# A two-layer field interaction kernel: two groups of exponentials added on GpSimd, four groups summed on TensorE

## What was changed

TensorE sums four operands a half instead of five: the groups 0, 1, 2 of `E` and a new buffer `E34`, into which GpSimd adds the groups 3 and 4. The chunks are made in the order 3, 4, 0, 1, 2, so that the groups to be added come first, and the PSUM banks are dealt out anew. GpSimd does one addition between its two weightings, and the other between product and shift of the next arguments. The copy of `psZ` moves from ScalarE to VectorE; the exponential of layer 0 and the q casts move to the head of the half on ScalarE; the row sums of layer 0 move ahead of the q differences on VectorE; the last chunks of a tile, with their layer 0 products and the last spread, are reordered on TensorE (the loop is turned, so that they end the tile before). `spread` waits for the parts of the reciprocal one at a time.

```diff
+FA_ORDER = (3, 4, 0, 1, 2)
+ARG_BANK = [0, 1, 2, 1, 0, 2, 1, 0, 1, 2]
+ARG_BACK = [3, 3, 3, 2, 4, 3, 3, 3, 2, 4]
...
+        E34 = sb("E34", [P, 2, GU * G])
...
             # sums, on TensorE
-                for fa in range(FA):
+                for fa in range(4):
+                    if fa == 3:
+                        pe.wait_ge(pair_done, i + 1)
                     for ul in range(GU):
-                        mm = nc.tensor.matmul(psS[32 * ul:32 * ul + 32, 0:G], ones_f[:, h], E[:, e, fa, ul * G:(ul + 1) * G],
-                                              start=h == 0 and fa == 0, stop=h == 1 and fa == FA - 1, skip_group_check=True)
+                        x = E[:, e, fa, ul * G:(ul + 1) * G] if fa < 3 else E34[:, h, ul * G:(ul + 1) * G]
+                        mm = nc.tensor.matmul(psS[32 * ul:32 * ul + 32, 0:G], ones_f[:, h], x,
+                                              start=h == 0 and fa == 0, stop=h == 1 and fa == 3, skip_group_check=True)
...
             # spread, on TensorE
-                pe.wait_ge(part_step, 4 * (t + 1))
...
+                for n in range(3):
+                    if h == 0 and p == 0:
+                        pe.wait_ge(part_step, 4 * t + (1, 3, 4)[n])
+                    for j in range(2):
...
             # TensorE's body: the end of the second half, one turn later in the loop
+                    def last_chunks():
+                        chunks(7)
+                        if live(T):
+                            l0_product(T, 9, 11)
+                        if live(t - 1):
+                            spread(t - 1, 1, 1)
+                        chunks(8)
+                        if live(T):
+                            l0_product(T, 11, NCH0)
+                        chunks(9)
...
             # TensorE's body, first half
                             l0_transpose(T, 2)
+                        chunks(7)
+                        if live(T):
                             l0_transpose(T, 3)
-                        chunks(7)
...
             # ScalarE's body
+                    if h == 1 and live(t + 4):
+                        exp0(t + 4, s)
+                    if h == 1 and live(t + 2):
+                        q_cast(t + 2, s, 1)
                     chunks(0, 1, 2)
...
-                        if live(t - 2):
-                            z_copy(t - 2, s)
...
             # GpSimd
+            def pair_sum(t, h, e):
+                i = 2 * t + h
+                pool.wait_ge(exp_done, CHUNKS * i + 4)
+                if pos(i - 1):
+                    pool.wait_ge(sum_done, i - 1)
+                nc.gpsimd.tensor_tensor(E34[:, h], E[:, e, 3], E[:, e, 4], ALU.add).then_inc(pair_done, 1)
...
+                if s == 1 and live(t + 3):
+                    a_rows(t + 3, 2)
+                if live(t + 4):
+                    weight0(t + 4, s)
+                if live(t):
+                    pair_sum(t, 1, 2 * s + 1)
+                if live(t + 4):
+                    values0(t + 4, s)
                 if s == 0 and live(t + 4):
                     a_rows(t + 4, 1)
-                if live(t + 4):
-                    weight0(t + 4, s)
-                if s == 0 and live(t + 4):
-                    a_rows(t + 4, 2)
                 if live(t + 5):
-                    args0(t + 5, 1 - s)
+                    args0_product(t + 5, 1 - s)
+                if live(t + 1):
+                    pair_sum(t + 1, 0, 2 * (1 - s))
+                if live(t + 5):
+                    args0_shift(t + 5, 1 - s)
...
             # VectorE's body
+                if live(t - 2):
+                    z_copy(t - 2, s)
+                if r:
                     normalise(t - 1, 0, 0, 2 * (1 - s))
                     normalise(t - 1, 0, 1, 2 * (1 - s))
...
+                if live(t + 4):
+                    sum0_of(t + 4, s)
                 if live(t + 2):
                     q_stage(t + 2, s, 2)
                 if live(t + 4):
-                    sum0_of(t + 4, s)
                     recip0(t + 4)
```

More of the change, by code:

```diff
@@ L29 @@
 CHUNKS = FA * 2
-ARG_BANK = [0, 1, 2, 0, 1, 2, 0, 1, 2, 1]
-ARG_BACK = [4, 2, 4, 3, 3, 3, 3, 3, 3, 2]
+FA_ORDER = (3, 4, 0, 1, 2)
+ARG_BANK = [0, 1, 2, 1, 0, 2, 1, 0, 1, 2]
+ARG_BACK = [3, 3, 3, 2, 4, 3, 3, 3, 2, 4]
 Q_STEPS, Q_CASTS = 5, 4
@@ L137, in cin_kernel @@
         exp_done = sem("exp_done")
+        pair_done = sem("pair_done")
         sum_done = sem("sum_done")
@@ L170, in cin_kernel, with turned_tiles_of @@
         block = ctx.enter_context(nc.Block())
+        def turned_tiles_of(engine, body, between):
+            body(FIRST, FIRST % 2, 0)
+            for t in range(FIRST, LOOP0):
+                body(t, t % 2, 1)
+                between(t)
+                body(t + 1, (t + 1) % 2, 0)
+            with engine.Fori(LOOP0 // 2, LOOP1 // 2) as pair:
+                for s in range(2):
+                    body(pair * 2 + s, s, 1)
+                    body(pair * 2 + s + 1, 1 - s, 0)
+            for t in range(LOOP1, END):
+                body(t, t % 2, 1)
+                between(t)
+                if t + 1 < END:
+                    body(t + 1, (t + 1) % 2, 0)
         def tiles_of(engine, body, between=None):
@@ L312, in arg_chunk @@
             def arg_chunk(n, c, h, s):
-                fa, a = divmod(c, 2)
+                fa, a = FA_ORDER[c // 2], c % 2
                 bank = ARG_BANK[c]
@@ L341, in spread @@
                 i = 2 * t + h
-                pe.wait_ge(part_step, 4 * (t + 1))
                 if pos(2 * i + p):
                     pe.wait_ge(norm_done, 2 * i + p)
-                for j in range(2):
-                    for n in range(3):
+                for n in range(3):
+                    if h == 0 and p == 0:
+                        pe.wait_ge(part_step, 4 * t + (1, 3, 4)[n])
+                    for j in range(2):
                         mm = nc.tensor.matmul(psB[:, j * G:(j + 1) * G], bck[:, h, 2 * p + j, :], r_part[:, n, :],
-                                              start=n == 0, stop=n == 2)
+                                              start=n == 0 and j == 0, stop=n == 2, skip_group_check=True)
                 mm.then_inc(spread_done, 1)
@@ L397, in _, with body @@
             s_of = [0]
-            def body(t, s):
+            def body(t, s, end):
                 T = t + 3
@@ L409, in chunks @@
                                 arg_chunk(n, c, h, s)
+                    def last_chunks():
[8 more added lines that the diff above has]
+                        chunks(9)
+                    if h == end == 1:
+                        last_chunks()
+                    if end:
+                        continue
                     if h == 0 and live(t):
@@ L454, in body @@
                             l0_product(T, 7, 9)
[L455 to L463, removed]
             def between(t):
@@ L467, in between @@
                     pe.wait_ge(loaded, 16 * N_CONST)
-                if t == 0:
+                if t == -1:
                     pe.wait_ge(bck_ready, 1)
-            tiles_of(pe, body, between)
+            turned_tiles_of(pe, body, between)
             zb = E[:].rearrange("p (n s) a g -> p n (s a g)", n=2)
             pe.wait_ge(loaded_cw1, 48)
+            pe.wait_ge(z_copied, TILES)
             for n in range(B // P):
@@ L507, in exps @@
                         act.wait_ge(z_done, n - 3)
-                    nc.scalar.activation(E[:, e, c // 2, (c % 2) * 2 * G:(c % 2 + 1) * 2 * G], psA[:, ARG_BANK[c], 0:2 * G],
+                    nc.scalar.activation(E[:, e, FA_ORDER[c // 2], (c % 2) * 2 * G:(c % 2 + 1) * 2 * G], psA[:, ARG_BANK[c], 0:2 * G],
                                          ACT.Exp).then_inc(exp_done, 1)
@@ L550, in a_casts @@
                 nc.scalar.copy(a_part[:, n], a_row[:]).then_inc(a_cast, 1)
[L552 to L557, removed]
             def body(t, s):
@@ L582, in body @@
                         chunks(7)
-                        if live(t - 2):
-                            z_copy(t - 2, s)
+                        if s == 1 and live(t + 3):
+                            a_casts(t + 3, 1)
+                        chunks(8, 9)
+                    else:
+                        if s == 0 and live(t + 4):
+                            a_casts(t + 4, 0)
                         if s == 1 and live(t + 3):
                             a_casts(t + 3, 2)
[L587 to L590, removed]
-                        if live(t + 4):
-                            exp0(t + 4, s)
-                        if s == 0 and live(t + 4):
[L594 to L598, removed]
+                        chunks(3, 4, 5, 6, 7, 8)
                         if live(T):
@@ L631, in products0, with args0_product @@
                                         w_sb[:, 0:3 * F].rearrange("p (n f) -> p n f", n=3), ALU.mult).then_inc(small0, 1)
-            def args0(T, s):
+            def args0_product(T, s):
                 pool.wait_ge(small0, T + 1)
@@ L639, in args0, with args0_shift @@
```

(11 more changed lines are left out.)

## The computation

```python
for wq, wk, wv, cw in params:
    x0_wk = inputs * wk
    x0_wv = inputs * wv
    xi_wq = res * wq
    phi = jnp.einsum('bfk,bgk->bkfg', x0_wk, xi_wq)
    alpha = jax.nn.softmax(phi, axis=2)            # over the 40 fields f
    x = alpha * jnp.transpose(x0_wv, (0, 2, 1))[:, :, :, None]
    x = x.reshape(Bb, Kk, -1)
    out = jnp.einsum('bkc,cj->bjk', x, cw[0])
    outs.append(out)
    res = out
cat = jnp.concatenate(outs, axis=1)
return cat.sum(axis=-1)                            # sum over k
```

## Where the time went without the edit

| | |
|---|---|
| time, median of 3 runs | 2842.98 us (2840.89 to 2847.33) |
| the profiled execution | 2851.44 us, span 2849.5 us |
| PE busy (share of the span) | 2702.4 us (95%) |
| DVE busy | 2107.5 us (74%) |
| POOL busy | 1899.0 us (67%) |
| ACT busy | 1877.5 us (66%) |
| from 200 to 2600 us of the span: PE, DVE, POOL, ACT busy | 2363.13, 1916.93, 1750.60, 1696.46 us of 2400 |
| granted TensorE clock from 200 to 2600 us | 1.00 |

### One profiled run, no edit

The page is one execution under the profiler, slowest core; times in us unless marked ns, Lnnn a source line. Parts: engine busy times, 40 slices in busy tenths (PEclk is TensorE's granted clock), DMA queues, the critical chain, the costliest instruction groups (busy, mean ns, idle before and its releaser), DMA issues.

```text
span 2849.5 us, 103040 instructions
## 1 busy us (share of the span) xinstructions
PE 2702.4 (95%) x34688; PEld 2206.9 (77%) x34688; DVE 2107.5 (74%) x2697; ACT 1877.5 (66%) x4353; POOL 1899.0 (67%) x1353
## 2 busy tenths in 40 slices
PE   3899999999999999999999999999999999999679
PEld 3678787878777878787787778787878787887479
DVE  4678887888777878787878778787878787876500
ACT  2677777776767676767676767676777777775322
POOL 6777777777777777777777776767676767673000
PEclk8999999999999999999999999999999999999889
DMA  5222222222222222222222222222222222223494
GB/s 155 67 57 54 54 54 55 54 54 53 56 53 54 53 55 54 57 50 57 52 59 48 60 49 60 48 61 48 61 47 61 48 61 47 60 54 85 89 168 86
DMA packets 418487, 177.96 MB, mean 62 GB/s; under 512 B 338771, under 2 KB 417683, under 8 KB 417811
## 3 DMA queue, kind: packets, MB, share of 16 engines
q1 hardware_dynamic: 418442, 177.34, 27.5%
HBM read 96.39 MB, written 80.77 MB: 62 GB/s over the span
## 4 chain that ended last, share of the span: by engine, by line
PE 80%; ACT 8%; issue 6%; SPq 2%; DMA 2%; DVE 1%; POOL 1%; ACTq 0%; DVEq 0%; POOLq 0%
PE psM L389 18%; PE psS L336 16%; PE psA L320 14%; PE psZ L362 12%; PE psB L347 8%; ACT E L508 5%; ACT y0T L519 3%; PE psZ L482 3%; PE psM L381 3%; PE psZ L367 3%; PE psM L395 2%; PE psM L492 1%; DMA cw_sb<-cw 1%; SPq L270 1%; SPq L213 1%
## 5 line engine op out<-in xcount | busy, mean ns | idle before, releaser
L508 ACT ACTIVATE E<-psA 128x400 f32<-128x400 f32 x2560 | 1174.2, 507 | 527.0 <-PE psA L320 513.0
L772 DVE TENSOR_TENSOR E<-E,psB 128x2000 f32<-128x2000 f32 x512 | 1138.3, 2223 | 360.9 <-PE psB L347 360.9
L320 PE MATMUL psA<-q_st,a_diag 128*128 128x200 bf16 x5120 | 746.7, 252 | 24.0 <-ACT E L508 13.6
L389 PE MATMUL psM<-cw_sb,y0T 124*128 124x200 f32 (+1 forms) x3328 | 732.9, 341 | 0.0
L660 POOL TENSOR_TENSOR arg<-arg,rec 128x1600 f32<-128x1600 f32 x128 | 368.5, 2879 | 452.3 <-DVE rec L733 452.3
L320 PEld LDWEIGHTS psA<-q_st,a_diag 128*128 128x128 bf16 x5120 | 510.2, 119 | 158.2 <-ACT E L508 65.4
L389 PEld LDWEIGHTS psM<-cw_sb,y0T 124*128 124x128 f32 (+1 forms) x3328 | 534.5, 192 | 0.3 <-ACT y0T L519 0.2
L336 PE MATMUL psS<-E,ones_f 128*32 128x200 f32 x10240 | 491.1, 337 | 0.1
L662 POOL TENSOR_TENSOR arg<-arg,s 128x1600 f32<-128x1600 f32 x128 | 467.4, 3651 | 10.0
L336 PEld LDWEIGHTS psS<-E,ones_f 128*32 128x32 f32 x10240 | 306.6, 110 | 122.2 <-issue 0.6
L362 PE MATMUL psZ<-E,v_st 128*32 128x200 f32 x8192 | 396.1, 334 | 5.0 <-DVE E L772 5.0
(11 more groups left out here) (47 smaller groups left out, 1971.9 us busy)
## 6 DMA issues: line engine op xcount, KB each, us to landing
q_st<-q_parts SPq DMA_DIRECT2D x256, 200.0 KB, 3.6
a_diag<-a_parts SPq DMA_DIRECT2D x2048, 3.8 KB
q_parts<-q_out SPq DMA_DIRECT2D x128, 250.0 KB, 2.0
E<-z_dram SPq DMA_DIRECT2D x16, 1000.0 KB, 12.3
q_parts<-q_out SPq DMA_DIRECT2D x128, 100.0 KB, 2.0
z_dram<-zS SPq DMA_DIRECT2D x512, 25.0 KB, 1.6
z_dram<-zS SPq DMA_DIRECT2D x512, 12.5 KB, 1.4
q_parts<-q_out SPq DMA_DIRECT2D x128, 50.0 KB, 1.8
```

The lines of the kernel that those rows point to most:

```text
L320: mm = nc.tensor.matmul(psA[:, bank, j * G:(j + 1) * G], a_diag[:, s, u, :, fa], q_st[:, s, u, :], start=True, stop=True)
L389: mm = nc.tensor.matmul(psM[:, 0, 0:J], y0T[0:n, c, :], cw0_sb[0:n, c, :], start=i == 0, stop=i == NCH0 - 1)
L508: nc.scalar.activation(E[:, e, c // 2, (c % 2) * 2 * G:(c % 2 + 1) * 2 * G], psA[:, ARG_BANK[c], 0:2 * G], ACT.Exp).then_inc(exp_done, 1)
L772: v.tensor_tensor(x, x, psB[:, 0:2 * G].unsqueeze(1).to_broadcast((P, FA, 2 * G)), ALU.mult).then_inc(norm_done, 1)
```

## On the chip

New time over old: 1.0189, so slower.

The changed kernel took 2896.26 us (2894.71 to 2901.53) against 2842.74 us of the kernel before, a ratio of 1.0189 (95% interval 1.0171 to 1.0207), so 1.9% slower. The prediction was 2797 us. From the start of one values pass of GpSimd to the next the mean over the run is (2650.3 - 17.6) / 127 = 20.73 us, before it was (2596.1 - 17.6) / 127 = 20.30 us.

A forecast was written before the change was run, and what follows sets the result against it. GpSimd's loop was to bound the kernel: 16.4 us plus two additions gave 19.3 to 20.1 us, plus about 0.2, taken as near 20.1 us a tile. Saving 0.35 us times 128, about 45 us, gave 2797 us, range 2740 to 2860.

The forecast's parts named there:

- GpSimd takes over as the bound: Forecast that GpSimd's loop with both additions replaces TensorE as the limit, near 20.1 us a tile.
- an addition at 1.83 us: GpSimd's added pass over 800 elements, taken as half of a 1600-element pass with both operands streaming: 1.83 us.
- 12.49: GpSimd's stretch from the weight pass to the end of the shift, before the change: 12.49 us.
- the sum of the round: GpSimd's loop per tile: 16.4 us before, 19.3 to 20.1 us with both additions, plus about 0.2 us.
- a step of `a_row` and hand-overs: Small extra work in GpSimd's loop, put at about 0.2 us a tile.
- way back: From the exponential on ScalarE through VectorE's row sums and reciprocal to GpSimd's weight pass: 3.92 us.
- VectorE's queue: Strongest way to slower: row sums queue behind normalisation and maximum steps, loop 20.7 us, about 2875 us; slower had 0.19.
- 20.45 us as the pace before: Tile time of the kernel before, read as 1430.17 - 1409.72 in the steady part, with TensorE bounding.
- TensorE's gain: Four groups instead of five take 0.74 us a tile off TensorE's sums; TensorE alone would gain 95 to 120 us.
- The rest of the reordering: TensorE's transposes and last spread get work ahead of their waits: perhaps 19.5 instead of about 19.7 us a tile.

## Afterwards

### Why the prediction was wrong

**The main cause.** The time is set by a round that runs through three engines: GpSimd's weight pass, addition, values pass, next product, addition and shift, then ScalarE's exponential beside GpSimd's product `s` and VectorE's maximum steps, then VectorE's row sums, q differences and reciprocal, then the weight pass again. With the two additions of 1.90 us in it the round is 20.7 us. With both additions taken out, and nothing else changed in the order, the kernel took 2809.99 us instead of 2896.26 us. With the additions kept and yet another group taken off TensorE it took 2891.97 us, so a further group of TensorE's sums is worth 4 us. There TensorE waited for GpSimd's values pass in every tile (26.1 us from 300 to 2500 us) and VectorE's maximum steps for `s` in every other (17.8 us).

Two things stay open. No run took out only one addition, so how the 86 us divide between them isn't shown. And the way from the values pass over TensorE's transposes and VectorE's normalisations, which holds one addition only, may be as long as the way over the shift; no run tells the two apart.

**Right: GpSimd takes over as the bound.** The prediction said so, and put an addition at 1.83 us; it measured 1.90 us. From the start of the weight pass to the end of the shift its terms give 12.49 + 2 x 1.83 + 0.2 = 16.35 us. The trace of the changed kernel shows 1439.05 - 1422.87 = 16.18 us in one tile, and 1456.39 + 2.89 - 1443.42 = 15.86 us in the next.

**Wrong: the sum of the round.** For a step of `a_row` and hand-overs 0.2 us a tile were named but not carried on: with those passes of 16.35 us and a way back of 3.92 us the round comes to 20.27 us, not to the "near 20.1" that the forecast used. Against the 20.45 us assumed for a tile before, that leaves 0.18 us a tile, 23 us instead of 45 us, so about 2820 us instead of 2797 us.

**Wrong: the way back, from the end of the shift to the weight pass.** It was put at 3.92 us, the exponential, row sums and reciprocal back to back as the trace before had them, with the q differences beside the exponential and the maximum steps over before its end (1411.86 + 1.55 = 1413.41):

```profile
1411.78 0.26 DVE L723 SCALAR_TENSOR_TENSOR m<-s,s0m,t 128x40 f32<-128x40 f32 x1
1411.99 0.37 DVE L751 TENSOR_TENSOR q_out<-qf,q_out 128x200 bf16<-128x200 f32 x1
1412.27 0.36 DVE L752 TENSOR_TENSOR q_out<-qf,q_out 128x200 bf16<-128x200 f32 x1
```

With the change it measured 1422.87 - 1417.84 = 5.03 us in one tile and 1443.42 - 1439.05 = 4.37 us in the next, and the tiles take these two values in turn, 4.70 us on average. The missing 0.78 us, 100 us in 128 tiles, has two parts beside a hand-over of 0.04 us.
- The row sums started 2.24 us after the exponential did in the first tile (1420.12 - 1417.88) and 1.56 us in the second (1440.65 - 1439.09), against 1.58 us before, so 0.32 us on average. The exponential now starts right behind the shift, and so do GpSimd's `s` and the maximum steps that need it. Before, the maximum steps were over 1.4 us ahead of the exponential's end; now they are over with it in one tile and 0.36 us behind it in the other (1419.52 + 0.26 = 1419.78 against 1419.42), where two bound steps follow ahead of the row sums.
- From the start of the row sums to the weight pass it took 2.75 and 2.77 us instead of 2.34 us, so 0.42 us more. The change puts the q differences between row sums and reciprocal, 0.55 us (1422.39 - 1421.84).

The prediction named VectorE's queue as the way to 2875 us, with a loop of 20.7 us, and gave a slower kernel 0.19. A loop of that length is what was measured (20.73 us), though not only by the way named, and half of what was missing could be read from the diff: the q differences, which the prediction didn't name, stand between the row sums and the reciprocal in the new body.

**Wrong: 20.45 us as the pace before.** One pair of rows was read as the tile. The sum blocks of the other half in the same chain were 20.13 us apart, and the mean over the run is 20.30 us:

```profile
1419.76 1.83 PE psS L336 x40
...
1439.89 1.83 PE psS L336 x40
```

The margin for GpSimd's round was 0.15 us smaller than assumed, 19 us in all. This is why a loop of 20.7 us gave 2896 us and not 2875 us. Of the 99 us between 2797 us and 2896 us the sum is 22, this pace 19 and the round itself the rest: its way back 0.78 us longer than put, GpSimd's own passes 0.33 us shorter.

**Wrong in size: TensorE's gain.** It was put at 95 to 120 us. Without additions, five groups took 2854.01 us and four took 2809.99 us, so 44 us. Matmuls of 0.74 us go in each tile, but the wait of TensorE for VectorE's normalisation before its last spread grows by 0.40 us: from 300 to 2500 us it was 27.7 us in 108 tiles with five groups and is 72.7 us in 110 tiles with four. The rest of the reordering, put at up to 0.2 us a tile of gain, cost 6.6 us.

**Stretch.** Three of VectorE's small instructions, which now run beside the end of GpSimd's shift and its small work, grew by 0.62 us a tile in sum, and `s` itself from 0.44 to 0.58 us. Taking it from two of them alone gained nothing: with these made reductions of one tensor the time went to 2918.24 us, because the hold-up moved to the instructions behind them. Without any addition, but with GpSimd's small work held until VectorE's second normalisation was done, the kernel took 2894.44 us. That shows that late small work can cost this much, but in another round: GpSimd itself waited there for VectorE in every tile.

How much of the round would go if the stretch went everywhere stays open; no run had VectorE's steps free of it with the additions in place. An estimate from the starts above bounds it: in one tile of two the row sums start as the exponential ends, so only the other can gain ahead of them, (2.24 - 1.56) / 2 = 0.34 us a tile, 44 us in all, and the bound steps are in that too.

### What to carry to other kernels

When work moves to an engine that looks a third idle, walk its round through all engines in the new program order, and write down every instruction that stands in a queue between two links, not only the links. Idle time that waits for a round trip is no free time for work inside the round: here GpSimd was busy 67% of the span before and 83% after, and the kernel became 1.9% slower. A small instruction of VectorE with two SBUF tensors belongs where GpSimd waits; here one that started beside a GpSimd pass of 2.88 us took 3.04 us.

### What was not expected of the hardware

- One subtraction of 128x200 on VectorE took 3.04 us instead of 0.36 us when it started 0.06 us after a GpSimd pass of 2.88 us. Moving two such instructions by one place in the program cost 491 us (3387.24 against 2896.26 us). TensorE's granted clock was 0.91 in the mean there instead of 1.00; how much of the 491 us that makes was not measured.
- GpSimd's speed depends on the operands: 1600 elements took 2.88 us with one operand held over each row and 3.65 us where both run; 800 elements with both running took 1.90 us.
- Where VectorE's second operand came from PSUM (the normalisation of 2000 elements), the mean from 300 to 2500 us was 2223 ns with the additions and without them.
